# Lookups of the following batch placed between the row sums of this one, on TensorE

### What is the reference?

```python
# layer 2: relations
norm = 1.0 / deg[edge_type * num_nodes + dst]
hw = einsum('nd,rdo->rno', x, weight)
msg = hw.reshape(N_REL * num_nodes, -1)[edge_type * num_nodes + src] * norm[:, None]
out = segment_sum(msg, dst, num_segments=num_nodes) + x @ self_weight + bias
...
# layer 4: attention, twice with 8 heads of 64, once with 1 head of 128
h = (x @ W).reshape(n, heads, -1)
e = leaky_relu(sum(h * a_src, -1)[src] + sum(h * a_dst, -1)[dst], 0.2)
ex = exp(e - segment_max(e, dst)[dst])
alpha = ex / (segment_sum(ex, dst)[dst] + 1e-16)
out = segment_sum(h[src] * alpha[:, :, None], dst)
```

### What does the change do?

The order of TensorE's instructions in the three passes is changed. Before, a turn made the four lookups of batch b and then the sums of the four rows of batch b - 1. After, it makes the sums of row 0 of batch b - 1, lookup 0 of batch b, the sums of row 1, lookup 1, and so on; lookup 3 is the last of the turn. The waits of the lookups stand ahead of lookup 0, and the semaphore of the finished lookups is raised by lookup 3. The bank of a row's sums is now worked out in front of each row instead of for all four at once. No matmul is added or left out, and the other engines' programs are as they were.

```diff
--- before.py
+++ after.py
@@ -53,6 +53,7 @@
 VL = T_CHUNKS * P
 ROW_SLOTS = 3 * BATCH
 AT_ONCE = 2
+LOOK_UPS = ((0,), (1,), (2,), (3,))
 BATCHES = 2 + -(-(-(-TILES // UNROLL) - 2) // UNROLL) * UNROLL
 T_PAD = BATCHES * UNROLL
 DEG_LO = 25
@@ -1060,45 +1061,48 @@
                     values, n_values = parts_of(what), 3 * lookup_values(what)[1]
                     flat_banks = banks[:, :, :].rearrange("p k c -> p (k c)")
 
-                    def look_up(b, s, found):
-
-                        if later(b, 2):
-                            pe.wait_ge(sem("joined"), at["joined"] + b - 1)
-                        pe.wait_ge(sem("onehot_turned"), at["onehot_turned"] + b + 1)
-                        for k in range(BATCH):
+                    def look_up(b, s, found, rows):
+
+                        for k in rows:
+                            if k == 0:
+                                if later(b, 2):
+                                    pe.wait_ge(sem("joined"), at["joined"] + b - 1)
+                                pe.wait_ge(sem("onehot_turned"), at["onehot_turned"] + b + 1)
                             last = pe.matmul(banks[:, 4 + s, k * n_values:(k + 1) * n_values], onehot_t[:, s, k * P:(k + 1) * P],
                                              values[:, bass.ds(found[k], 1), 0:n_values], start=True, stop=True)
-                        last.then_inc(sem("looked_up"), 1)
-
-                    def sum_rows(b, s, r, turn, found):
+                            if k == BATCH - 1:
+                                last.then_inc(sem("looked_up"), 1)
+
+                    def sum_row(b, s, r, turn, found, k):
                         cols, halves = (D, 1) if what == "norm" else (HALF, 2)
-                        bank_of = [nc.s_assert_within(pe.snap((w & 1) << 10), 0, 1024, skip_runtime_bounds_check_because="one bit") for w in found]
-                        for k in range(BATCH):
-                            if k % 2 == 0:
-
-                                pe.wait_ge(sem("sums_free"), found[k + 1] + (at["sums_free"] + 1))
-                                pe.sem_inc(sem("sum_begun"), 1)
-                            if what == "norm" and k == 0:
-                                for q in range(BATCH):
-                                    pe.wait_ge(sem(f"gathered{r * BATCH + q}"), at[f"gathered{r * BATCH + q}"] + turn * 16 + 16)
-                            pe.wait_ge(sem("weighted"), at["weighted"] + b * BATCH + k + 1)
-                            for x in range(halves):
-                                row = rows_g[:, r * BATCH + k, 0:D] if what == "norm" else rows_w[:, s, k, x * HALF:(x + 1) * HALF]
-                                last = pe.matmul(flat_banks[:, bass.ds(bank_of[k] + 512 * x, cols)], onehot[:, s, k, :], row,
-                                                 start=False, stop=True, skip_group_check=True)
-                            last.then_inc(sem("sum_ready"), 1)
+                        bank = nc.s_assert_within(pe.snap((found[k] & 1) << 10), 0, 1024, skip_runtime_bounds_check_because="one bit")
+                        if k % 2 == 0:
+
+                            pe.wait_ge(sem("sums_free"), found[k + 1] + (at["sums_free"] + 1))
+                            pe.sem_inc(sem("sum_begun"), 1)
+                        if what == "norm" and k == 0:
+                            for q in range(BATCH):
+                                pe.wait_ge(sem(f"gathered{r * BATCH + q}"), at[f"gathered{r * BATCH + q}"] + turn * 16 + 16)
+                        pe.wait_ge(sem("weighted"), at["weighted"] + b * BATCH + k + 1)
+                        for x in range(halves):
+                            row = rows_g[:, r * BATCH + k, 0:D] if what == "norm" else rows_w[:, s, k, x * HALF:(x + 1) * HALF]
+                            last = pe.matmul(flat_banks[:, bass.ds(bank + 512 * x, cols)], onehot[:, s, k, :], row,
+                                             start=False, stop=True, skip_group_check=True)
+                        last.then_inc(sem("sum_ready"), 1)
 
                     def visit(b, s, r, turn):
                         found = windows_of(pe, b)
-                        if later(b, 1):
-                            look_up(b, s, found[BATCH:])
-                            sum_rows(b - 1, 1 - s, (r - 1) % 3, turn - (r == 0), found[:BATCH])
-                        else:
-                            look_up(b, s, found[:BATCH])
+                        if not later(b, 1):
+                            look_up(b, s, found[:BATCH], range(BATCH))
+                            return
+                        for k in range(BATCH):
+                            sum_row(b - 1, 1 - s, (r - 1) % 3, turn - (r == 0), found[:BATCH], k)
+                            look_up(b, s, found[BATCH:], LOOK_UPS[k])
 
                     def last_sums(b, s, r, turn):
                         found = windows_of(pe, b)
-                        sum_rows(b - 1, 1 - s, (r - 1) % 3, turn - (r == 0), found[:BATCH])
+                        for k in range(BATCH):
+                            sum_row(b - 1, 1 - s, (r - 1) % 3, turn - (r == 0), found[:BATCH], k)
 
                     loop_turns(pe, visit, last_sums)
                 elif kind == "dense":
```

### Where does the old version spend its time?

One profiled execution on the slowest core, in us unless ns is written; L12 is line 12 of the kernel. 1 busy time (PEld: TensorE's weight loads), 2 busy tenths in 40 slices (PEclk: granted clock), 3 DMA queues, 4 the chain that ended last, 5 costly groups with the idle time before them and its releaser, 6 DMA issues.

```text
span 5507.5 us, 100732 instructions
## 1 busy us (share of the span) xinstructions
PE 3977.2 (72%) x18840; PEld 2932.7 (53%) x18841; DVE 3584.7 (65%) x9165; ACT 936.5 (17%) x2494; POOL 2465.0 (45%) x2488
## 2 busy tenths in 40 slices
PE   6555557995555555496788888884788888884787
PEld 3321115864444444375566666664566666663787
DVE  8969995213444444524777777774577777777698
ACT  8702452021000000024000000002100000001554
POOL 0000000006777777500766667660476676662343
PEclk9979999995555555598999999997899999997899
DMA  2001236753333333272877777770577777772233
GB/s 59 2 2 49 92 115 250 283 201 77 78 77 76 76 77 76 52 277 82 239 222 224 224 222 224 224 202 29 171 227 223 224 223 224 223 223 75 104 130 103
DMA packets 329494, 820.44 MB, mean 149 GB/s; under 512 B 66784, under 2 KB 186544, under 8 KB 316593
## 3 DMA queue, kind: packets, MB, share of 16 engines
q0 software_dynamic: 155136, 489.97, 31.4%
q1 hardware_dynamic: 174257, 329.20, 18.0%
HBM read 748.34 MB, written 70.61 MB: 149 GB/s over the span
## 4 chain that ended last, share of the span: by engine, by line
PE 61%; issue 18%; DVE 13%; ACT 5%; DMA 2%; DVEq 1%; ACTq 0%; POOL 0%; SPq 0%; POOLq 0%
PE banks L1087 36%; PE banks L1069 8%; PE banks L964 7%; PE banks L1128 3%; PE banks L942 3%; DVE arena L1384 2%; DVE arena L1163 2%; DVE arena L1595 1%; DVE arena L1598 1%; DVE x_cur L1429 1%; ACT arena L688 1%; ACT arena L693 1%; DVE arena L1381 1%; PE banks L1042 1%; PE banks L859 1%
## 5 line engine op out<-in xcount | busy, mean ns | idle before, releaser
L1087 PE MATMUL banks<-arena 128*128 128x260 f32 (+1 forms) x8080 | 2004.3, 408 | 296.0 <-issue 279.4
L1087 PEld LDWEIGHTS banks<-arena 128*128 128x128 f32 x8080 | 1603.6, 221 | 533.4 <-issue 351.8
L641 POOL DMA_INDIRECT arena<-att_table,visit_src x1616 | 1528.0, 946 | 682.3 <-issue 399.5
L641 POOL DMA_INDIRECT arena<-rel_table,visit_rel_row x808 | 766.9, 949 | 1526.4 <-DVEq L1627 1258.9
L1682 DVE TENSOR_TENSOR arena<-arena,banks 128x1024 f32<-128x1024 f32 x808 | 949.9, 1217 | 42.2
L1069 PE MATMUL banks<-parts,arena 128*128 x2424 | 457.5, 195 | 555.3 <-issue 328.7
L1069 PEld LDWEIGHTS banks<-parts,arena 128*128 128x128 bf16 x2424 | 234.8, 99 | 924.3 <-issue 919.4
L1644 DVE TENSOR_REDUCE looked_up_values<-banks 128x64 f32<-128x192 f32 (+1 forms) x606 | 195.6, 323 | 689.6 <-PE banks L1069 689.6
L797 ACT ACTIVATE arena<-banks 128x260 f32 (+3 forms) x125 | 40.2, 363 | 3171.9 <-PE banks L1087 3171.9
L1670 DVE TENSOR_TENSOR arena<-banks,visit_dst 128x512 f32<-128x512 f32 x404 | 278.8, 690 | 246.4 <-PE banks L1087 246.4
L942 PE MATMUL banks<-arena 128*128 128x400 f16 x1184 | 280.0, 346 | 201.1 <-DVE arena L1384 114.2
(11 more groups left out here) (283 smaller groups left out, 3919.1 us busy)
## 6 DMA issues: line engine op xcount, KB each, us to landing
arena<-c_matrix SPq DMA_DIRECT2D x36, 3200.0 KB, 10.6
arena<-visit_rows SPq DMA_DIRECT2D x606, 128.0 KB, 3.3
arena<-c_matrix SPq DMA_DIRECT2D x28, 1600.0 KB, 7.0
c_matrix<-arena SPq DMA_DIRECT2D x200, 200.0 KB, 1.9
arena<-att_table,visit_src POOLq DMA_INDIRECT x1616, 3.9
rel_table<-arena SPq DMA_DIRECT2D x26, 512.0 KB, 2.7
att_table<-arena SPq DMA_DIRECT2D x52, 256.0 KB, 2.0
arena<-rel_table,visit_rel_row POOLq DMA_INDIRECT x808, 2.5
```

Source lines behind the costliest of these rows:

```text
L641: pool.indirect_dma_start(rows_g[:, n % ROW_SLOTS, 0:cols], None, table, bass.IndirectOffsetOnAxis(ap=index[:, n:n + 1], axis=0)).then_inc ...
L1087: last = pe.matmul(flat_banks[:, bass.ds(bank_of[k] + 512 * x, cols)], onehot[:, s, k, :], row, start=False, stop=True, skip_group_check=True)
```

### What were the times without the change?

| what | value |
|---|---|
| time, median of 3 runs | 5519.47 us (5513.89 to 5520.09) |
| profiled execution | 5509.36 us, span 5507.5 us |
| TensorE busy | 3977.2 us (72%) |
| VectorE busy | 3584.7 us (65%) |
| GpSimd busy | 2465.0 us (45%) |
| chain that ended last | TensorE 61%, issue 18%, VectorE 13% |
| sums (L1087) in that chain | 36% |
| lookups (L1069) in that chain | 8% |

### Did it help?

Slower: a run takes 24.4% more time than it did.

The changed kernel takes 6864.88 us (6862.79 to 6876.12, 4 runs) against 5519.78 us before: a ratio of 1.244 (95% interval 1.2418 to 1.2461), +1345 us. The slowdown was forecast, but its size was not: the time lies far above the range.

A forecast was written before the change was run, and what follows sets the result against it. The prediction took TensorE to be the limit in the two attention passes, at 5.34 us a batch. It summed 5519 + 606 (attention passes) + 90 (relation pass) = 6215 us, range 6080 to 6440.

The forecast's parts named there:

- the open wait: Attention passes: TensorE idles 2.27 us from last lookup to first multiply's end, plus 0.15 us hand-overs; +606 us over 404 batches.
- The hidden issue: Attention passes: the lookups' issue hides under running sums, leaving 0.15 us per lookup; batch 6.8 to 6.9 us including wait.
- The block term: Attention passes: a batch's sums and four lookups on TensorE take about 3.77 + 4 x 0.15 = 4.4 us.
- The clock: the step that failed: TensorE's clock should stay full, with TensorE some 65% busy in the attention passes; nothing added to the time.
- The rival in the prediction: Attention passes: clock falls to its lower level, sums take up to 3.77 us more per batch, time passes 7000 us; 7%.
- The relation pass: Relation pass: about 1.44 us from last lookup to weighted one-hot replaces about 1.0 us hidden issue; +90 us in 202 batches.
- The rival, a faster kernel: Next sums find weights ready, so only 1.0 us hidden issue per batch counts: 5115 us; chance of faster 0.02.

### Why was the prediction wrong: right about the open wait, wrong that the clock would hold?

The main cause of the +1345 us is that the last lookup of a batch now comes just ahead of the sums that need weights made from it. The time from that lookup through VectorE's joins and the first multiply is no longer covered: TensorE stands idle 2.6 us in each attention batch, and its clock falls on top of that. When all four lookups were put behind the first row's sums, so that three rows of sums lay behind them, the kernel took 5513.6 us, the time of the kernel before (ratio 0.9996). The loss has three parts, told apart by four kernels that all keep the last lookup behind the last sums:

| lookups | wait left idle | wait filled with unused matmuls |
|---|---|---|
| one behind each row's sums (the change) | 6864.9 us, clock 0.79 | 6290.4 us, clock 1.00 |
| all four behind the last row's sums | 6140.6 us, clock 0.92 | 5959.8 us, clock 1.00 |

(The clock is TensorE's granted clock in the first attention pass.) The parts do not simply add up, as they act on one another. The fall of the clock costs 574 us with the lookups between the sums and 181 us with all four in one block; putting the lookups between the sums costs 331 us at full clock and 724 us with the wait idle.

- **The open wait.** The prediction said that TensorE would stand idle for 2.27 us and 0.15 us of hand-overs in every attention batch. The trace shows 2.57 to 2.58 us, with the lookups between the sums or in one block. So the mechanism was right, and the size nearly. The kernel with the lookups in one block and the clock kept full is 5959.8 - 5512.7 = +447 us slower than the kernel before. That is the wait less what the block hides: the 1.57 us of lookups and issue in the old batch shrink to 0.09 us, and 2.57 us of wait come in, about 1.1 us more in each of 404 batches.
- **The hidden issue.** The prediction expected lookups between the sums to cost 0.15 us each, a block of 4.4 us, and 6.8 to 6.9 us for a batch. With the lookups between the sums at full clock, the block took 4.67 us to the end of the last lookup and the wait 2.58 us: 7.25 us. The block term was nearly right, but one block of lookups behind four rows of sums hides them better, 0.26 us in all. Rows of sums with lookups between them started 1.44 us apart at first, then 1.07 and 1.01, where 0.94 us is a row's own time. More instructions are not the reason. TensorE ran 27,316 register instructions (ALU_OP and FUSED_REGOPS) in the changed kernel and just as many with the lookups in one block. They only stand on other lines: 6,051 and 3,630 of the two kinds on the lookups' line and 2,430 and 612 on that of the sums' banks with the change, 4,845 and 2,424 and then 3,636 and 1,818 with the block. A likely reading is that the first row's sums are too short to hide the register work of the lookup and of the next row. No run tests it.
- **The clock: the step that failed.** The prediction held that the clock would stay full, gave 7% to its fall, and put nothing for it into the sum. It knew of a stretch at full clock with TensorE 56% busy and of one at half with 57%, and expected some 65% after the change. In the attention passes the clock fell from 0.98 to 0.79, and the mean sum matmul grew from 397 to 530 ns. With the 2.6 us wait filled by matmuls that nothing reads, the clock was 1.00, the sums' mean 406 ns, and the kernel 574 us faster. This is the largest of the three parts, and it is missing from the predicted sum. The rival in the prediction was also too coarse: it put the time over 7000 us if the clock fell to its lower level, and the clock did neither that nor stay full. It went back and forth, and the time came out between.
- **The relation pass.** +90 us was predicted and +46 us came. The prediction took it for an open wait, less the issue that is hidden. But with the lookups in one block the sums of this pass waited as long for VectorE (1.7 us, against 1.6 to 1.7 us with the change), and its last sums began only 0.5 us later than in the kernel before: there the wait just took the place of the issue that the block hides. So the +46 us go with the lookups between the sums. The clock was 0.50 before and after, so nothing was lost to it there.
- **The rival, a faster kernel**, needed the weights ready in time. They are ready only when rows of sums lie behind the lookups: with none the wait was 2.58 us, with one about 1.5 us, with three none. Even then the kernel was no faster, as the four lookups still took about 1.2 us of a batch in most turns.

The sum with the measured terms: in the same 600 us stretch, a batch took 5.43 us before, 600 / (1331 / 16) = 7.21 us with the change and the wait filled, and 8.66 us with the change alone. 404 x (7.21 - 5.43) = 719 us for the wait and the interleaving, where the prediction had 606; 404 x (8.66 - 7.21) = 586 us for the clock, where it had nothing; and 46 us for the relation pass: 1351 us, against 1345 us measured.

Two things are open. No run put the lookups singly between the sums and yet early, with two or three rows of sums behind the last, so what interleaving costs without an open wait is not measured. And why the clock fell further with the lookups between the sums (0.79) than with one block (0.92), when the idle wait was the same 2.57 us, is not settled. The matmuls of a turn are more spread out in time there, and filling the wait brought back full clock in both, but no run separates density from the length of the turn.

The Trainium skill, "TensorE: Matmul & The Clock Gate", section "A second HAM failure mode: psum-queue depth-cycling", tells of a kernel that cycles through PSUM banks and whose TensorE idles briefly between groups of matmuls, often enough that the clock goes back and forth between its two levels. The trace agrees with that: rows of sums were 0.99 us apart in one batch and 1.95 us apart in another of the same pass, though from 2800 to 3400 us TensorE was never idle longer than 2.84 us at a time.

### What carries over to other kernels?

In a software pipeline, ask of every moved producer which consumer comes next on the same engine: hiding the issue of a producer gains less than is lost if the consumer's wait then starts at its end (here 1.57 us of lookups and issue could be hidden, at the price of 2.57 us of wait). Price a new idle stretch on TensorE twice, once as idle time and once as the clock that may fall over all the matmuls around it; if the latter is in doubt, give it a real share of the range, not a few per cent. Filling the wait with matmuls that nothing reads is a quick way to measure that second price (574 us of 1345 us here). Before register instructions are blamed for a cost, count them over all lines, as the profile may only have moved them from one line to another.

### What did the runs show of the hardware beyond the expected?

- The clock did not follow TensorE's busy share. In the first attention pass it was 0.79 with TensorE 69% busy (the change) and 0.92 with 63% busy (all four lookups behind the last sums). It was 1.00 with 56% busy at 500 to 550 us of the kernel before, and 0.50 with 61% busy in the changed kernel's relation pass (2000 to 2050 us). Low clock itself raises the busy share, as each matmul takes longer (530 ns against 397 ns), so in these kernels the share was no guide to the clock.
- Matmuls whose address comes from a register are issued slowly, and not every order hides it. Four lookups took 0.26 us in all in one block behind four rows of sums, and 1.19 us in most turns when they stood behind one row. The number of sums ahead is not the whole of it: in the kernel before, the lookups also followed four rows of sums, and took 1.20 us (3309.05 to 3310.25). What makes the difference was not tested. In the block kernel the window numbers of the next turn (a load of 0.30 us and its registers) are read during the wait, and in the kernel before during the sums.
- In the kernel before, lookups were issued 0.32 to 0.36 us apart both in the relation pass, at the lower clock of 1.2 GHz, and in the attention passes, at 2.4 GHz. The Trainium skill, "Advanced Engine Details and Errata", section "Clock Domains", says that TensorE's sequencer is not behind the clock gate and keeps its own rate; this agrees with those equal distances.
